# Second attention of a convolution, attention and expert kernel: first half with query blocks of 160, 384, 512 and 512

**Profile.** One profiled execution on the slowest core, in us unless ns is written; L12 is line 12 of the kernel. 1 busy time (PEld: TensorE's weight loads), 2 busy tenths in 40 slices (PEclk: granted clock), 3 DMA queues, 4 the chain that ended last, 5 costly groups with the idle time before them and its releaser, 6 DMA issues. The chain is left out here.

```text
span 1375.7 us, 27785 instructions; the slowest of 8 cores (1370.7 to 1375.7 us)
## 1 busy us (share of the span) xinstructions
PE 1264.2 (92%) x10686; PEld 701.8 (51%) x10686; DVE 983.4 (71%) x1925; ACT 817.8 (59%) x1409; POOL 217.2 (16%) x267
## 2 busy tenths in 40 slices
PE   4499399999999999999887899999999999989999
PEld 2477267777777777777552133333333333323444
DVE  6388367777777777777546888989879798824673
ACT  3277176666666666666442066666666766677542
POOL 5222233232223232222035000000000000000000
PEclk9799699999999999999877599999999999999999
DMA  9547985756666665755035000000000000001000
GB/s 288 168 185 264 257 216 155 189 148 176 167 166 160 173 164 157 185 151 134 2 95 162 31 1 7 1 7 1 7 4 5 19 1 18 1 7 30 6 7 12
DMA packets 114694, 134.97 MB, mean 98 GB/s; under 512 B 24488, under 2 KB 112087, under 8 KB 113151
## 3 DMA queue, kind: packets, MB, share of 16 engines
q1 hardware_dynamic: 113554, 126.89, 33.9%
q10 hardware_dynamic: 1008, 6.31, 1.4%
HBM read 41.15 MB, written 24.49 MB: 48 GB/s over the span
## 5 line engine op out<-in xcount | busy, mean ns | idle before, releaser
L1656 DVE TENSOR_REDUCE maxima_of_parts<-max_ps 128x1 f32<-128x448 f32 x686 | 383.7, 617 | 52.1 <-PE max_ps L1514 45.1
L1712 ACT ACTIVATE weights<-s_ps 128x768 f32<-128x768 f32 (+1 forms) x400 | 308.7, 823 | 146.6 <-PE s_ps L1529 146.0
L995 DVE CUSTOM_DVE_ANT_1 minus_logits<-logits_ps,bias_table 128x784 f32<-128x784 f32 x196 | 189.9, 970 | 78.3 <-PE logits_ps L873 78.3
L1514 PE MATMUL max_ps<-k_stack,q_stack 96*128 96x448 bf16 (+1 forms) x728 | 237.0, 378 | 3.1 <-DVE maxima_of_parts L1656 3.0
L1100 ACT ACTIVATE probs<-minus_logits,minus_max 128x784 f32<-128x784 f32 x196 | 185.3, 945 | 86.1 <-DVE minus_max L995 86.1
L1529 PE MATMUL s_ps<-q_stack,k_stack 99*128 99x384 bf16 (+1 forms) x800 | 197.2, 333 | 6.8 <-ACT weights L1712 5.9
L1542 PE MATMUL sums_ps<-weights,values 128*32 128x384 f32 (+1 forms) x1600 | 175.3, 510 | 0.7 <-ACT weights L1712 0.3
L763 DVE COPY probs_turned<-turned_ps 128x512 f32<-128x512 f32 x196 | 135.2, 690 | 48.8 <-PE turned_ps L897 48.8
L897 PE MATMUL turned_ps<-identity_w,probs 128*128 128x128 f32 x1176 | 163.6, 275 | 1.3 <-ACT probs L1100 0.9
L1514 PEld LDWEIGHTS max_ps<-k_stack,q_stack 96*128 96x128 bf16 (+1 forms) x728 | 66.6, 97 | 170.0 <-DVE maxima_of_parts L1656 133.1
L897 PEld LDWEIGHTS turned_ps<-identity_w,probs 128*128 128x128 f32 x1176 | 133.7, 141 | 32.3 <-issue 23.7
(11 more groups left out here) (220 smaller groups left out, 1417.8 us busy)
## 6 DMA issues: line engine op xcount, KB each, us to landing
k_window_stack<-k_window_parts SPq DMA_DIRECT2D x294, 196.0 KB, 3.8
samp<-scratch_samples SPq DMA_DIRECT2D x46, 360.0 KB, 3.0
scratch_samples<-samples_sb SPq DMA_DIRECT2D x3, 3528.0 KB, 12.7
scratch_samples<-parts_then_samples SPq DMA_DIRECT2D x2, 3528.0 KB, 13.7
bias_table<-in_bias_table ACTq DMA_DIRECT2D x1, 5408.0 KB, 28.9
q_window_stack<-scratch_qw_parts SPq DMA_DIRECT2D x42, 112.0 KB, 3.6
k_stack<-w SPq DMA_DIRECT2D x42, 112.0 KB, 2.3
patch<-in_patches SPq DMA_DIRECT2D x3, 1152.0 KB
```

Source lines behind the costliest of these rows:

```text
L995: dve.tensor_tensor_reduce(out=logit[:, g].rearrange("p (h r c) -> p h r c", h=2, c=RS), in0=wide_bank("logits", n, g)[:, :, 0:HS].rearran ...
L1514: last = pe.matmul(bank[size * place_of:size * place_of + size, 0:ROWT], qs[u][0:KD, j, first:first + size], ks[u][0:KD, j, keys], start=T ...
L1656: dve.tensor_reduce(most[:, half, i, kc:kc + 1], bank[:, 0:ROWT], AX.X, ALU.max).then_inc(max_out, 1)
L1712: act.activation(prob[:, k % RING, :, 0:width], sps[s % 2][:, :, 0:width], ACT.Exp, scale=float(HC ** -0.5)).then_inc(weights_ok, 1)
```

**Old kernel.**

- median of 3 runs: 1380.69 us (1376.78 to 1437.93)
- the profiled execution: 1377.52 us, span 1375.7 us
- PE busy: 1264.2 us, 92%
- DVE busy: 983.4 us, 71%
- ACT busy: 817.8 us, 59%
- maxima, `max_ps` reduced by DVE: x686, 383.7 us
- exponentials on ACT (with the 832-wide form): x400, 308.7 us
- mean granted clock, 8 cores: 0.950 to 0.956

**Task.**

```python
q = x @ Wq; k = x @ Wk; v = x @ Wv              # x: layer norm of 3136 tokens, 128 channels
q, k, v = (split(q), split(k), split(v))        # 8 heads of 16 channels
sim = jnp.einsum('bhid,bhjd->bhij', q, k) * SCALE
attn = jax.nn.softmax(sim, axis=-1)
out = jnp.einsum('bhij,bhjd->bhid', attn, v)
out = out.transpose(0, 2, 1, 3).reshape(b, n, H * DH)
return out @ Wo + bo
```

**Change tried.** The four blocks of the first four heads are 160, 384, 512 and 512 queries wide, in place of 384, 384, 384 and 416. The second half keeps 416, 384, 384 and 384. The buffer that holds a block's sums grows from 416 to 512 columns; the ring of exponentials, which takes the widest block, grows with it. The 32 left over queries (OWN % C), which all four heads share in one tile, move from the last block of the first half to its first one, so the tiles of 128 rows to be reduced are 5, 12, 16, 16 in place of 12, 12, 12, 13.

```diff
-        self.sums = m.sb("sums_sb", [C, 3 * C + OWN % C])
+        self.sums = m.sb("sums_sb", [C, 4 * C])
...
-        widths = [[3 * C, 3 * C, 3 * C, 3 * C + LEFT], [3 * C + LEFT, 3 * C, 3 * C, 3 * C]]
+        widths = [[C + LEFT, 3 * C, 4 * C, 4 * C], [3 * C + LEFT, 3 * C, 3 * C, 3 * C]]
```

**After the run.** The kernel now needs 0.9% more time.

The kernel with the change took 1390.64 us (median of 5 runs, 1388.01 to 1420.23) against 1380.69 us before (1375.88 to 1485.39). The ratio to before is 1.009, with a 95% interval of 1.0057 to 1.0124: about 0.9% slower. Executions in which one die ran slower as a whole (1420.23 us here) are not in the ratio.

A forecast was written before the change was run, and what follows sets the result against it. In the second attention TensorE was taken to bind inside a block, VectorE ahead of the first and in the block of 160. 26 us gained less 23 lost gave 3 us faster, 1378 us, range 1368 to 1393.

The forecast's parts named there:

- the sum: First four blocks: 262 us against 239, so 23 us lost against 26 gained ahead of them; net 3 us faster, 1378 us.
- Ahead of the first block: Stretch before the first weights: 84 maxima become 35, so 49 reductions at 0.534 us, 26 us, go.
- The block of 160: First block: VectorE binds at 2.14 us a tile, TensorE needs 1.53; 51 us instead of 61.
- A round 6 us: Block of 160: some 6 us for splits, turns and edges, on top of VectorE's 45 us.
- some 70%: Narrow block: TensorE only some 70% loaded, so the clock might stay at 0.50 or fall there.
- The wide blocks: Blocks of 384, 512 and 512: about 67 instead of 57.5, about 74.5 instead of 59, and 69.7 against 61.4 us.
- The price of 0.0034 us for a query of width: Key tiles inside a block: 2.30 us at 384 queries, 2.41 at 416, so 0.0034 us for each query of width.
- Gain and loss: 26 us gained ahead of the first block, 23 us lost over the first four blocks; net 3 us faster.
- The rival: Narrow block: clock stays or falls low, block about 72 us, kernel about 1399 us; no chance of its own given.

**Why the prediction was wrong.**

The forecast was 1378 us, 3 us faster than before, in a range of 1368 to 1393; it came out 0.9% slower. The time lay in the range, but the direction was missed, and the range held it by its width: the sum had no term for what happened.

**The main cause.** TensorE's clock was at half for much of the new block of 160 queries: it rose late, and on most cores it fell again. In the profiled execution that block took 56.3 to 67.3 us on the eight cores, at mean clocks of 0.92 to 0.60, and the slowest core is what is measured. Of the 13.3 us that this core lost between the first maximum and the end of the fourth block, 10.8 went with the low clock. When only the logits and value products of the narrow block were issued twice, which gives TensorE more work there, the block took 56.8 to 58.2 us on the eight cores, at clocks of 0.93 to 0.96, and the kernel 1380.33 us instead of 1390.64.

**Ahead of the first block: right.** 49 fewer reductions at 0.534 us were to save 26 us; the stretch from the first maximum to the load of the exponential's table went from 49.6 to 22.5 us, 27.1 saved.

**The block of 160: the step that failed.** The sum had 51 us for it, with VectorE setting the pace at 2.14 us a key tile, against 61 for the old block. VectorE did set that pace, 2.13 us, where the clock was full. But the step took the clock for full throughout. It was 0.50 for the first 7 to 18 us of the block, depending on the core, and fell again later on six of the eight; a tile then takes 2.83 us, bound by TensorE. Counted from its first exponential the block took 55.0 to 66.0 us, where the old one took 60.3; from the table load, as in the other figures here, 56.3 to 67.3, where the old one took 61.6.

The rest of the same term was too small even where the clock did not fall again. On core 3 VectorE was busy for 50.0 of the 57.5 us: 45 for its 84 reductions and 5 for splits and copies. It idled for the other 7.4: some 2.7 us before its first reduction, 1.8 in gaps between tiles while the clock was 0.50, 0.7 at the turn in mid-block and 2.2 at the end. A round 6 us had been put down for splits and waits together; they took some 12.

In the profile's busy share the light load hardly shows. From 780 to 785 us on core 0, ahead of the fall, TensorE was busy for 4.58 of 5.00 us (92%), where the forecast put its load at some 70%. In the old block of 384 queries it was busy throughout, as this window of core 2 of the kernel before shows:

```profile
800.00:816.00 16.00, 16.00 (x116) 5.97 (x112) 15.40 (x29) 10.51 (x15) 0.00 (x0) 1.00 0.00 1
```

**The wide blocks: right.** For the blocks of 384, 512 and 512 queries the sum had 67, 74.5 and 69.7 us. They took 67.5 (up to 69.8 on the cores whose clock was low as the block began), 75.1 and 69.0. The price of 0.0034 us for a query of width, and five reductions a tile at 2.67 us in the block of 384 (2.69 measured), carried over well.

**The balance.** Gain and loss were put at 26 and 23. On core 3, one of the two whose clock did not fall again once it had risen, they were 27.1 and 29.6: 2.5 us slower rather than 3 faster. Of the 6 us by which the loss was too small, nearly all lie in the narrow block. With a first block of 288 queries, whose clock did not fall again either, the kernel came out equal to before (1379.61 us, ratio 0.9999): the reductions moved behind the first exponentials were not hidden by them.

**The rival was named, and it happened.** The prediction said that the clock might stay or fall low in the narrow block, as TensorE is some 70% loaded there, and put the block at 72 us and the kernel at 1399. The block took up to 66 on that count and the kernel 1390.64. The sum stayed at 1378 beside it, and it was treated as one event. It happened on some cores and not on others, and the slowest of eight cores sets the time. Only one execution was profiled stage by stage, but in each of three others the slowest core had the lowest mean clock of the eight (0.937 to 0.946), and the fastest had 0.962 or 0.963.

The Trainium skill, "TensorE: Matmul & The Clock Gate", in its section on HAM oscillation, tells that pauses between bursts of matmuls bring the throttle back again and again. The falls at the turn in mid-block agree in kind, but the pauses of that section are waits for DMA, longer than the 1.2 us for which TensorE idled here. With that pause the clock fell on five of eight cores. With the logits and value products issued twice the pause was 0.9 us, and the clock fell on none; which of the two, the load or the shorter pause, kept it up stays open.

**What to carry to other kernels.**

Before a stage is rebalanced so that another engine binds, ask what TensorE's load will be there: below the binding engine's pace it may lose half its clock, as it did here, and become the bound itself. On eight cores count such an event at its worst core, not at its mean. When a kernel got slower and its cores have drifted apart, compare the clock of each core stage by stage before looking at the work.

**What the hardware showed that was not expected.**

- Adding matmuls made the kernel faster: 300 more instructions in one block, 1390.64 to 1380.33 us.
- A low clock can last. At the full clock TensorE had gaps in the narrow block; at half of it TensorE was busy without a gap (10.00 of 10 us), and on core 0 the clock still stayed at 0.50 for over 37 us.
- A TensorE that is busy in the profile isn't always given its full clock. With the maxima ahead of the first block of 160 issued twice, this window of core 0 has TensorE busy for all 16 us at 0.50:

```profile
740.00:756.00 16.00, 16.00 (x66) 4.78 (x65) 12.61 (x21) 0.00 (x0) 11.09 (x4) 0.50 0.57 190
```

- The same doubled maxima on the old widths ran at 1.00 for 28 us, and so they did for some 20 us on two of the eight cores of the run above. The runs do not show why. One difference is a kind of tile, that of 32 queries for each of four heads, which is one in five with the block of 160 and absent with the old widths; it was not tried by itself.
- In one execution of one program the same block ran at clocks from 0.60 to 0.92 on different cores of both dies, and the core that suffered changed from run to run: core 0 was the slowest in two runs of the kernel after and core 5 in two others.
